# Layer 3 of a four-layer model on one core: the order of sums, exponentials and a norm within a batch

### Which function is being tuned?

```python
xn = layernorm(x)
# attention part
q, k, v = split(xn @ W_qkv + b_qkv, 3)
A = softmax(causal(q @ k.T / sqrt(256)))
C = w0 * v_prev + w1 * v + w2 * v_next
attn = A @ C - diag(A)[:, None] * (w2 * v_next)
# feed-forward part: attention over the HEADS of one row, then a mixture of experts
h = rmsnorm(xn, gamma1)
q = (h @ Wq + bq).reshape(b, t, H, HD)
k, v = split(((h @ Wdown + bdown) @ Wup + bup).reshape(b, t, H, 2 * HD), 2)
att = softmax(einsum('bthd,btgd->bthg', q, k) / sqrt(HD))
out = einsum('bthg,btgd->bthd', att, v)
x1 = xn + (out @ Wo + bo)
h2 = rmsnorm(x1, gamma2)
gate = softmax(h2 @ Wg + bg)
x = x + attn + x1 + einsum('btd,edf,bte->btf', h2, We, gate)
```

### Which lines change?

Three functions call the same steps in another order.

```diff
 # POOL, loop over i
-                if i:
-                    rms(i - 1, 1)
-                else:
+                if i == 0:
                     rms(1, 0)
                 for t in range(TT):
                     pool.wait_ge(heads_exped, ONE + 2 * i + t // 2 + 1)
                     if t % 2 == 0:
                         pool.wait_ge(*side.when_freed("hv", i, t // 2))
                     products(AV, i, t)
+                    if t == 0 and i:
+                        rms(i - 1, 1)
 # DVE, loop over i
                 maxima(i)
+                sum_heads(QK, i, 2)
                 if i:
                     add_x1(i - 1)
-                sum_heads(QK, i, 2)
+                sum_heads(QK, i, 3)
+                subtract_max(i, 1)
                 diagonals(i)
                 add_attention(i)
-                sum_heads(QK, i, 3)
-                subtract_max(i, 1)
 # ACT, loop over i
                 exp_heads(i, 0)
+                exps(i)
                 if i:
                     x1_rows(i - 1)
-                exps(i)
                 attention_columns(i)
                 if i + 1 < B:
                     h1_rows(i + 1)
                 if i:
                     h2_rows(i - 1)
+                exp_heads(i, 1)
+                if i:
                     h2_columns(i - 1)
-                exp_heads(i, 1)
-                if i:
                     gate_exps(i - 1)
```

More of the change, by code:

```diff
@@ L4145, in _ @@
                     h2_rows(i - 1)
-                    h2_columns(i - 1)
                 exp_heads(i, 1)
                 if i:
+                    h2_columns(i - 1)
                     gate_exps(i - 1)
```

### What does the profiler show before the change?

One profiled execution on the slowest core, in us unless ns is written; L12 is line 12 of the kernel. 1 busy time (PEld: TensorE's weight loads), 2 busy tenths in 40 slices (PEclk: granted clock), 3 DMA queues, 4 the chain that ended last, 5 costly groups with the idle time before them and its releaser, 6 DMA issues. The chain is left out here.

```text
span 3441.4 us, 46451 instructions
## 1 busy us (share of the span) xinstructions
PE 3045.0 (88%) x14629; PEld 1851.1 (54%) x14629; DVE 2115.2 (61%) x6568; ACT 1393.6 (40%) x3126; POOL 1392.3 (40%) x981
## 2 busy tenths in 40 slices
PE   7849995999699997999999998799999659999888
PEld 4427773666355554455444544565666435555554
DVE  4569998995544424566666654422223468888787
ACT  4425664543366662344444443122332333333331
POOL 1426100656254441122222211143005598888883
PEclk9879997999799998999999998789999879999999
DMA  5577543332300001000000000312223200000000
GB/s 188 181 254 226 178 150 116 107 113 74 126 1 1 1 1 44 7 19 2 19 19 19 19 13 13 132 65 82 86 85 94 79 0 7 7 7 7 7 7 13
DMA packets 138092, 221.08 MB, mean 64 GB/s; under 512 B 12800, under 2 KB 106240, under 8 KB 137088
## 3 DMA queue, kind: packets, MB, share of 16 engines
q1 hardware_dynamic: 99040, 146.92, 13.0%
q0 software_dynamic: 18432, 50.36, 4.7%
q10 hardware_dynamic: 20384, 20.84, 1.8%
HBM read 107.45 MB, written 110.62 MB: 63 GB/s over the span
## 5 line engine op out<-in xcount | busy, mean ns | idle before, releaser
L2228 POOL TENSOR_SCALAR_AFFINE_SELECT a_probs<-a_probs 128x512 f32<-128x512 f32 x128 | 79.9, 636 | 547.0 <-ACT a_probs L2505 547.0
L3601 POOL TENSOR_TENSOR c_prod<-c_att,c_v 128x2048 f32<-128x2048 f32 x64 | 287.3, 4531 | 30.8 <-DVE c_att L3661 30.8
L2316 DVE CUSTOM_DVE_ANT_0 a_ps_s<-a_ps_s,a_hide_row,a_fmax 128x384 f32<-128x384 f32 (+3 forms) x512 | 247.8, 554 | 78.5 <-PE a_ps_s L2020 78.2
L3601 POOL TENSOR_TENSOR c_prod<-c_q,c_k 128x2048 f32<-128x2048 f32 x64 | 286.7, 4515 | 14.7 <-ACT c_k L4012 12.4
L1521 POOL TENSOR_TENSOR a_probs<-a_probs,a_causal 128x512 f32<-128x512 f32 (+1 forms) x96 | 157.3, 1650 | 218.2 <-ACT a_probs L1750 218.1
L1750 ACT ACTIVATE a_probs<-a_ps_s 128x512 f32<-128x512 f32 (+1 forms) x384 | 170.8, 538 | 121.4 <-PE a_ps_s L1390 121.4
L3435 PE MATMUL c_side<-c_w_e,c_h2T 128*128 128x512 f32 x448 | 210.8, 628 | 4.1 <-DVEq L3808 4.1
L2505 ACT ACTIVATE a_probs<-a_ps_s 128x512 f32<-128x512 f32 (+1 forms) x384 | 171.2, 535 | 76.4 <-PE a_ps_s L2042 75.8
L703 PE MATMUL p_side<-p_w_expert,p_sortedT 128*128 x636 | 171.3, 393 | 0.0
L2888 POOL DMA_INDIRECT b_rows<-y_scratch,b_slot_int x64 | 63.2, 988 | 239.8 <-issue 239.8
L3661 DVE TENSOR_REDUCE c_att<-c_prod 128x128 f32<-128x2048 f32 x64 | 143.3, 2278 | 19.8 <-POOL c_prod L3601 18.0
(11 more groups left out here) (508 smaller groups left out, 7288.8 us busy)
## 6 DMA issues: line engine op xcount, KB each, us to landing
p_sorted_in<-sorted_scratch SPq DMA_DIRECT2D x39, 512.0 KB
y_scratch<-p_y_out SPq DMA_DIRECT2D x39, 512.0 KB
sorted_scratch<-all_zero ACTq DMA_DIRECT2D x1, 12160.0 KB, 57.7
sorted_scratch<-all_zero SPq DMA_DIRECT2D x1, 9088.0 KB, 30.0
b_sorted_in<-sorted_scratch SPq DMA_DIRECT2D x17, 512.0 KB, 4.7
y_scratch<-b_y_out SPq DMA_DIRECT2D x17, 512.0 KB, 3.2
sorted_scratch<-all_zero ACTq DMA_DIRECT2D x1, 8192.0 KB, 32.0
all_x_res<-x SPq DMA_DIRECT2D x8, 512.0 KB, 5.0
```

Of the source, the lines that this page charges most:

```text
L2316: last = nc.vector.tensor_tensor_reduce(out=there, in0=there, in1=hide_row[:, (TT - 1 - t) * P:], scale=HD ** -0.5, scalar=fmax[i % 2][:, ...
L3601: nc.gpsimd.tensor_tensor(out, left[:, heads].broadcast_to([P, HALF, HEADS, HD]), right.broadcast_to([P, HALF, HEADS, HD]), ALU.mult).then ...
```

### What were the times without the change?

| | |
|---|---|
| median of 3 runs | 3440.87 us (3438.62 to 3442.56) |
| profiled execution | 3443.17 us, of which the trace spans 3441.4 |
| PE busy | 3045.0 us, 88% of the span |
| DVE busy | 2115.2 us, 61% |
| ACT busy | 1393.6 us, 40% |
| POOL busy | 1392.3 us, 40% |
| mean granted clock of PE | 0.93 of full speed |

### What did the forecast say?

No engine was full: TensorE, ScalarE and GpSimd waited for one another. Gains of 18.2 (batches 2 to 5), 3.1 (batch 6) and 5.0 (last), less 2.0 (batch 1), made 24.3 us: 3416.6 us, range 3403 to 3431.

### Did it help?

New time over old: 0.9949, so faster.

In the seven runs of each kernel that were taken side by side the changed one took 3428.03 us in the median (3422.57 to 3430.40) and the one before 3443.97 (3438.62 to 3450.66). The ratio is 0.9949, 95% interval 0.9940 to 0.9959: some 17.6 us less by the ratio (0.0051 x 3443.97; the two medians lie 15.9 apart), and faster by more than the 0.2% that the prediction set as its bound. The forecast was 24.3 us.

What follows compares the result with a forecast made beforehand.

Steps and rivals of the forecast that it cites:

- Exponentials: ScalarE, probabilities' exponentials ahead of x1_rows: TensorE's 3.88 us wait goes and attend ends at 3012.6 in batch 3.
- GpSimd's norm: Second norm behind two AV products: GpSimd's 4.01 us wait goes, h2 ready at 3013.9, TensorE waits 1.3 us for it.
- VectorE: Fourth QK sum ahead of the diagonals: ends near 3009, GpSimd's 4.86 us wait goes, diagonals just covered.
- Batch 6: Layer 3's batch without shifts: TensorE's own path binds, 82.30 to 79.2 us, a gain of 3.1.
- Last batch: Chain over VectorE from the first AV sum: QK sum 4.46 us earlier, about half a microsecond of ScalarE waits, gain 5.0.
- the clock's term of the sum: TensorE's clock in logits and experts, batches 2 to 5: 80.5 us a batch chosen between 81.98 and 78.52.
- The loop as read: Batches 2 to 5, path through GpSimd, ScalarE and TensorE at batch 3's profiled durations: 81.98 us a batch.
- the second fall: TensorE's clock dropping again to 1.2 GHz in the logits: costs 2.88 us in experts and 0.58 in logits.
- first rival: TensorE at 1.2 GHz through logits and experts in every batch: 81.98 us each, 3424 us in all; chance 0.15.
- the rule on which I had said it would hang: The skill's claim that transposes on TensorE do not engage full clock; if true, 3424 us would be the forecast.
- The third rival: VectorE and the gates bind first, batch 6's 82.30 us stays a floor: gain 14, 3427 us; chance 0.12.
- The fourth: Rival: norm behind the products makes h2 2 us later in six batches, 12 lost, 3453 us; chance 0.06.

### Why was the prediction right, and where it was off?

The time fell inside the range, 3 us from its upper end, and the order of events was the forecast one. Batch 3 starts 3.55 us earlier in the new trace (2958.59 against 2962.14); with that taken off:

- *Exponentials.* `attend` was to end at 3012.6, so 3009.05; it ended at 3004.51 + 4.58 = 3009.09.
- *GpSimd's norm.* h2 was to be ready at 3013.9, so 3010.35; it was at 3008.61 + 1.71 = 3010.32. The wait of 1.3 us was 1.27.
- *VectorE.* The fourth sum was to end near 3009, so 3005.5; it ended at 3001.16 + 4.47 = 3005.63, and TensorE waited for no bank at h2.
- *Batch 6*: 79.2 forecast, 78.91 measured, with no wait before the turn of h2, as forecast. *Last batch*: 5.0 and 5.35. VectorE's first sum of AV comes 5.1 us earlier there, as the sum had it (58.08 for 63.18), but not for the reason given alone: with VectorE's part by itself that sum stood at 63.89.

**The step that failed is the clock's term of the sum.** The loop as read gave 81.98 us and at full clock 78.52; I took 80.5, because "the second fall was not there in three of seven batches". It was there in all of batches 2 to 5: logits of 2.54 to 3.20 us, and 82.06, 82.08, 82.34, 82.04. That is the first rival's 81.98, and takes 6.5 of the 7.3 us that the sum was too high. (The gains of batches 2 to 5 come to 11.7 in place of 18.2.) In batch 3 the loop's other terms came out within 0.3 us, though GpSimd's first product followed hk's end by 1.37 us (1.58 forecast) behind a sum of AV on VectorE, which the loop did not name. The rest is batches 0 and 1, -3.4 for -2.0, less 0.6 that batch 6 and the last gained beyond the forecast. h2's time in batch 1 was as forecast, 2844.40 for 2848.0 less the 3.6 us by which layer 3 starts earlier. But the half microsecond allowed for the clock was too little: the turn of h2 took 1.97 us for 1.04 before and the logits 3.56 for 2.39, some 2.1 us.

The first rival's time came, but not by the rule on which I had said it would hang. The transposes ran at a granted clock of 1.00, ten of them in 1.25 us where they had taken 2.40; the clock fell behind them, in the logits. The Trainium skill ("TensorE: Matmul & The Clock Gate", Part 4: PE-mode transpose) has the full clock not engage for transposes; here it stayed on through 26 of them. The rise among transposes that the prediction weighed stands in batch 6 of the kernel before, and in its last batch (the 8 of `nextT` took 1.50 and 1.32 us); in batches 1 to 5 the 18 transposes behind the long wait all ran at 0.50 (2.40 and 1.9 us) and the clock rose in `attend`.

The third rival (a floor of 82.30 by VectorE and the gates) is refuted by 78.91, but the wait that it named is real: with the exponentials alone TensorE waits up to 4.79 us for h1T, and VectorE's part takes that away. The fourth did not come, but its mechanism exists: a late norm with TensorE waiting for h2 is what made the kernels with GpSimd's part and without VectorE's slower, at 88 to 91 us a batch.

What the prediction never asked is whether each part earns its place. It wrote that GpSimd's wait of 4.01 us "goes" and that the new wait is "the price of the edit", and priced both rightly; it did not set them against the same kernel without that part. There the wait of GpSimd is covered by TensorE's own work and h2 is on time, and each of batches 2 to 5 takes 3.2 to 4.8 us less. Of 741.7 - 703.3 = 38.4 us in the profiled layer, GpSimd's part gave 21.4 back; by the ratios (0.9905 and 0.9949) it is 0.44%, some 15 us.

### What carries over to other kernels?

Taking a wait from an engine that nobody waits for was worth nothing here, and the work put into it made other work late: read what stands behind the moved work, and price the change also without that part. Parts of a reordering do not add up. GpSimd's part cost 0.68% alone, 1.3% behind the early exponentials (0.9960 to 1.0088) and 0.44% in the whole change; VectorE's part gave 1.1 us of layer 3 alone and 29.5 behind the early exponentials, half of it (14.7 us in batches 1 to 6) the wait before `down`, which stands next in line there. Where the sum hangs on TensorE's clock, carry the sum at either level as a case of its own rather than a value chosen between them.

### What did the runs show of the hardware?

In batches 2, 3, 4 and 6 of the change without GpSimd's part the clock fell to 1.2 GHz though TensorE never waited longer than 1.62 us in a row, behind `attend`, a turn and the logits with waits of 1.62 and 1.02 us among them. That costs 1.70 us a batch (8.81 in place of 7.11 us for the 16 records of experts).

It repeats by place. In one execution each of three kernels that differ only off TensorE's path (without GpSimd's part; exponentials and VectorE's part; GpSimd's part in the last batch only) batch 5 alone escaped, at 77.21, 77.22 and 77.22 us, and batches 2, 3, 4 and 6 agree within 0.02 us. What sets one batch apart from the next was not settled: nearly the same sequence, with 0.40 us of waiting left before h2, kept the clock in the logits of batch 2 and lost it in batches 3 to 5.

One fp32 matmul of 128x512 stands in the trace as two records and takes 1.02 to 1.13 us by itself (some 0.9 each in a row of three), so a filler of one is as long as the shortest of these waits.
